# Routed experts in rows rounded up to 128 instead of 256: 36 blocks instead of 39

## The chip, the core and the metric

The kernel runs on one core of a Trainium2 chip. The metric is the device time of one execution, in microseconds; before the change the median of three runs is 1471.96 us (1471.91 to 1472.14). The core's engines each run a program of their own and wait for each other by semaphores: TensorE (PE in the profile, its weight loads PEld), VectorE (DVE), ScalarE (ACT), GpSimd (POOL) and SyncE (SP, which here only starts transfers).

## What is computed

One decoder layer on x of 32 sequences x 128 tokens x 256 features: self-attention, cross-attention, and a mixture of experts, each followed by a residual and a layer norm. The change touches only the mixture of experts:

```python
logits = x_flat @ gate_w.T                       # 4096 tokens, 8 experts
probs = softmax(logits)
top_w, sel = top_k(probs, 2); top_w = top_w / top_w.sum(-1)
h = gelu(einsum('th,ehf->tef', x_flat, W1) + b1) # 256 -> 1024 features
y = einsum('tef,efh->teh', h, W2) + b2           # 1024 -> 256
out = sum over the two chosen experts of top_w * y
out = out + gelu(x_flat @ sW1 + sb1) @ sW2 + sb2 # one expert that all tokens share
```

So 2 x 4096 = 8192 rows (a token with one of its experts) have to go through one of eight experts. How many rows each expert has is known only at run time.

## The kernel before

**Stages.** Attention and routing logits come first (to about 750 us of the span). Then come 55 blocks of two tiles, 256 rows each, in three parts: 10 blocks of the shared expert (part 0), 39 routed blocks (part 1) and 6 more shared blocks (part 2). While part 0 runs, VectorE works out which row of a sorted buffer in device memory, `xs_dram`, each token's two copies go to (`counts_before`, `places`), GpSimd scatters the tokens there by 64 indirect transfers (L778), and ScalarE's queue loads all experts' weights. During part 2 and after it the results are gathered, weighted, added and normalised.

**Why 39 blocks.** The program is fixed before the rows are known, so it provides for the worst case. A block of 256 rows belongs to one expert; each expert's rows are rounded up to whole blocks, which is at most (8192 + 8 x 255) // 256 = 39 blocks. Blocks that turn out empty are computed all the same; their rows carry a target beyond the end of the result buffer and are dropped when they are sent.

**One routed block** (`phase` in each engine's `blocks(part)`). TensorE turns its rows (`turn`, L1615, four transposes), multiplies with W1 (`up`, L1631) and with W2 (`down`, L1638). Values are split into a high and a low half-precision part, so each product takes three passes. `up` makes 8 groups m of 6 matmuls of 256 columns, 48 in all; `down` makes 2 tiles x 8 x 3 = 48. The `down` of a block runs inside the next block: each step m holds 6 matmuls of `up` and 6 of `down`, and the transposes stand after step 1. ScalarE applies GELU with the bias (`hidden`, L942, two calls for each of four banks), VectorE splits the result into its two parts (`split`, L1209 and L1211), copies the block's bias (`bias`, L1202), works out the target rows (`labels_to_rows`, L1369) and adds the second bias to the output (`result`, L1384), and GpSimd sends the rows (L790).

**How the expert is found.** Which expert a block belongs to is read at run time. TensorE and VectorE load its number from memory into a register (`expert_of`, L387; in the loop one packed number for two blocks, L378) and work out the addresses of the weights in the instruction queue: each new weight address costs a register instruction (FUSED_REGOPS in the profile, ISA in the instruction lists below). Four stand among six matmuls of `up`, and four among six of `down` in steps 0 to 3; in steps 4 to 7 `down` uses the same expert's addresses again and has none. Part 1 has three blocks written out, a loop of 17 pairs, and two blocks written out (blocks 37 and 38); a written-out block loads two numbers, its own expert's and that of the block before.

Of the kernel before, what the change touches and what calls it, by code (L numbers as in the profile page):

```python
# [6 lines left out]
I32 = mybir.dt.int32  # L7
# [32 lines left out]
BLOCKS = (TOP * TOKENS + EXPERTS * (ROWS_OF - 1)) // ROWS_OF  # L40
MOST = TOKENS // ROWS_OF
# [36 lines left out]
def decoder(nc, x, ctxT, mask, ln_w, ln_b, qkv_wT, qkv_b, out_wT, out_b, WqT, WkT, WvT, WoT, gate_wT, W1, b1T, W2, b2, out):  # L78
# [6 lines left out]
    with ExitStack() as ctx:  # L85
# [113 lines left out]
        b1_now = two("b1_now", [P, HC])  # L199
# [9 lines left out]
        block_expert = sb("block_expert", [P, BLOCKS], I32)  # L209
        block_expert_f = sb("block_expert_f", [P, BLOCKS])  # L210
        second = two("second", [P, TILES])

        three_experts = sb("three_experts", [P, (BLOCKS - 2) // 2], I32)

# [5 lines left out]
        scan = [sb(f"scan{k}", [P, BATCH, EXPERTS]) for k in range(2)]  # L220
# [9 lines left out]
        full = work[:, :, :].rearrange("p b e -> p (b e)")[:, 0:EXPERTS * MOST].rearrange("p (e k) -> p e k", e=EXPERTS)  # L230
        ends = [sb(f"ends{k}", [P, EXPERTS]) for k in range(2)]
        n_blocks = sb("n_blocks", [P, EXPERTS])
        block_no = sb("block_no", [P, BLOCKS, EXPERTS])
        past = sb("past", [P, BLOCKS, EXPERTS])
        codes = [sb(f"codes{h}", [P, (BLOCKS - 2) // 2]) for h in range(2)]
# [107 lines left out]
        def in_turn(eng, part, phase):  # L343
# [3 lines left out]
            pairs = (count - peeled - 1) // 2 if count > peeled else 0  # L347
# [14 lines left out]
        def with_experts(eng, part, phase):  # L362

            if part != 1:
                def shared(i, half, par):
                    late = part == 2 and isinstance(i, int) and i == 0
                    phase(i, half, par, SHARED, expert_of(eng, BLOCKS - 1) if late else SHARED)
                in_turn(eng, part, shared)
                return
            loaded = []  # L370

            def routed(i, half, par):
                if isinstance(i, int):
                    e = expert_of(eng, i)
                    phase(i, half, par, e, expert_of(eng, i - 1) if i > 0 else SHARED)
                    return
# [287 lines left out]
        def _(pool):  # L664
# [68 lines left out]
            for s in range(2):  # L733
# [5 lines left out]
            pool.iota(steps[:, :, :], pattern=[[0, EXPERTS], [ROWS_OF, MOST]], base=0, channel_multiplier=0,  # L739
                      allow_small_or_imprecise_dtypes=True)  # L740
            pool.iota(block_no[:, :, :], pattern=[[1, BLOCKS], [0, EXPERTS]], base=0, channel_multiplier=0,
                      allow_small_or_imprecise_dtypes=True)
# [71 lines left out]
        def _(act):  # L814
# [118 lines left out]
            def hidden(q, par, b):  # L933
# [23 lines left out]
            def blocks(part):  # L957
                count, before = PARTS_OF[part]

                def phase(i, half, par):  # L960
# [12 lines left out]
                    hidden(q, par, 0)  # L973
                    if not (part == 2 and i == count - 1):
                        x_high(q + 1, 1 - par)
                    for b in range(1, BANKS):
                        hidden(q, par, b)
# [14 lines left out]
        def _(dve):  # L992
# [208 lines left out]
            def bias(par, e):  # L1201
                dve.tensor_scalar(b1_now[par][:, :], b1_all[:, bass.ds(e, 1), :].rearrange("p a m -> p (a m)"), 1.0, None, ALU.mult  # L1202
                                  ).then_inc(b1_ready, 1)
# [53 lines left out]
            def counts_before():  # L1257
# [13 lines left out]
                dve.tensor_reduce(n_blocks[:, :], full[:, :, :], AX.X, ALU.add)  # L1271
                dve.drain()
                dve.tensor_copy(ends[0][:, :], n_blocks[:, :])
                dve.drain()
                end, d = 0, 1
                while d < EXPERTS:
                    dve.tensor_copy(ends[1 - end][:, 0:d], ends[end][:, 0:d])
                    dve.tensor_tensor(ends[1 - end][:, d:], ends[end][:, d:], ends[end][:, 0:EXPERTS - d], ALU.add)
                    dve.drain()
                    end, d = 1 - end, 2 * d  # L1280

# [450 lines left out]
```

## Time and profile before

| | |
|---|---|
| median of three runs | 1471.96 us |
| profiled execution, its own time | 1469.5 us |
| span in the profile, first to last instruction | 1467.8 us |
| PE, DVE, ACT, POOL busy | 89%, 69%, 47%, 32% of the span |
| granted TensorE clock, mean over the span | 0.943 |
| routed blocks (part 1), by the start of their first `up` and that of the first shared `up` after them | 901.4 to 1328.6 us |

The profile's rows name the line, the engine, the operation and what it writes and reads, with shapes in partitions x elements. "x6" is six instructions merged, and the time beside it reaches from the start of the first to the end of the last. An idle time in brackets names what ended it. PEldq and DVEq are the instruction queues of TensorE and VectorE, whose register instructions and loads into registers count as no busy time.

### The profile page before, as it was taken

To read this page: it belongs to the slowest core of one execution; us is meant where nothing else is said; L and a number is where in the kernel's file an instruction comes from. 1 tells how busy PE (TensorE), PEld (TensorE's weight loads), DVE (VectorE), ACT (ScalarE), POOL (GpSimd) and SP (SyncE) were. 2 spreads that over 40 slices of the span, in tenths; PEclk is the share of its full clock that TensorE was granted. 3 is DMA by queue.
4 is the path that set the end of the run, shared out by engine and by line. 5 is a ranking of instruction groups with operands and counts; after the bars stand their busy time and mean duration, and the time that the engine had idled before them with its cause. 6 is when DMAs were issued, how large, how long until landed. Compare 5 with 4: busy or idle time off the path is not lost.

```text
span 1467.8 us, 31853 instructions
## 1 busy us (share of the span) xinstructions
PE 1301.2 (89%) x10688; PEld 977.3 (67%) x10689; DVE 1019.4 (69%) x2123; ACT 696.8 (47%) x1601; POOL 476.5 (32%) x439
## 2 busy tenths in 40 slices
PE   4588999999999999999769687999999999999860
PEld 1355565666566666666448576889899899897650
DVE  4799888888888888885457454666666666665766
ACT  1254566666666666665324332444444444443332
POOL 4434434443454434442005551111121121111222
PEclk7899999999999999999869898999999999999985
DMA  5656333443334333430086861111111111110357
GB/s 184 178 167 178 106 101 98 132 129 109 117 121 132 120 100 98 132 109 12 8 301 232 273 199 61 47 48 44 50 41 44 44 47 44 50 38 27 122 161 230
DMA packets 105217, 162.75 MB, mean 111 GB/s; under 512 B 10301, under 2 KB 84542, under 8 KB 104896
## 3 DMA queue, kind: packets, MB, share of 16 engines
q1 hardware_dynamic: 93984, 128.27, 28.9%
q0 software_dynamic: 6816, 16.86, 3.2%
q10 hardware_dynamic: 4352, 16.78, 3.2%
q8 instruction: 38, 0.62, 0.2%
q14 instruction: 27, 0.22, 0.1%
HBM read 102.47 MB, written 61.23 MB: 112 GB/s over the span
## 4 chain that ended last, share of the span: by engine, by line
PE 46%; issue 22%; DVE 9%; POOLq 8%; POOL 7%; DMA 5%; DVEq 2%; ACT 1%; SPq 0%; ACTq 0%
PE up_psum L1631 16%; PE down_psum L1638 15%; POOLq L714 7%; PE ps_cross L1456 3%; PE ps_self L1456 2%; POOL xs_dram L778 2%; POOL rstd L697 2%; PE xT_psum L1615 2%; DMA xs<-x_dram 2%; PE ps_self L1483 1%; PE ps_cross L1483 1%; DVE piece_max L1144 1%; PE ps_cross L1565 1%; DMA xs_dram<-x_ring,row_of 1%; DVE minus_max L1091 1%
## 5 line engine op out<-in xcount | busy, mean ns | idle before, releaser
L942 ACT ACTIVATE hid<-up_psum,b_now,unscale 128x256 f32<-128x256 f32 x440 | 224.6, 561 | 353.8 <-PE up_psum L1631 320.5
L1638 PE MATMUL down_psum<-w,hid_parts 128*128 x1872 | 255.3, 273 | 0.0
L1631 PE MATMUL up_psum<-xsT,w 128*128 128x256 f16 x1872 | 255.3, 273 | 0.0
L704 POOL TENSOR_TENSOR qk_rn<-qk_ss,minus_half 128x32 f32<-128x32 f32 x32 | 173.8, 5432 | 188.7 <-DVE qk_ss L1060 188.7
L790 POOL DMA_INDIRECT y_dram<-ys,row_of x78 | 77.9, 999 | 377.2 <-DVE ys L1384 374.1
L1638 PEld LDWEIGHTS down_psum<-w,hid_parts 128*128 128x128 f16 x1872 | 183.2, 98 | 21.2
L1631 PEld LDWEIGHTS up_psum<-xsT,w 128*128 x1872 | 183.2, 98 | 20.8
L1209 DVE TENSOR_SCALAR hid_parts<-hid,scale 128x512 f16<-128x512 f32 x220 | 108.9, 495 | 122.6 <-ACT hid L942 122.4
L1211 DVE SCALAR_TENSOR_TENSOR hid_parts<-hid,scale,hid_parts 128x512 f16<-128x512 f32 x220 | 167.7, 762 | 16.6
L866 ACT ACTIVATE S<-ps_cross,minus_max 128x128 f32<-128x128 f32 x512 | 139.2, 387 | 21.4 <-DVE minus_max L1091 21.3
L697 POOL TENSOR_TENSOR rstd<-mv,minus_half 128x1 f32<-128x1 f32 x96 | 54.8, 571 | 247.4 <-DVE mv L1010 247.3
L1638 PE MATMUL down_psum<-w_sh,hid_parts 128*128 128x256 f16 x768 | 113.2, 289 | 18.5 <-DVE ys L1384 14.8
L1631 PE MATMUL up_psum<-xsT,w_sh 128*128 128x256 f16 x768 | 113.4, 289 | 1.6 <-DVE xsT L1197 1.6
L1638 PEld LDWEIGHTS down_psum<-w_sh,hid_parts 128*128 128x128 f16 x768 | 78.7, 104 | 34.2 <-DVE ys L1384 15.9
L1456 PE MATMUL ps_self<-w_qkv,hT 128*128 128x512 f32 (+1 forms) x256 | 94.1, 512 | 2.8 <-ACT hT L832 2.8
L1091 DVE TENSOR_REDUCE minus_max<-ps_cross 128x8 f32<-128x1024 f32 x64 | 78.3, 1224 | 22.5 <-PE ps_cross L1483 20.7
L1631 PEld LDWEIGHTS up_psum<-xsT,w_sh 128*128 128x128 f16 x768 | 80.0, 104 | 15.2 <-DVE xsT L1197 2.0
L1456 PEld LDWEIGHTS ps_self<-w_qkv,hT 128*128 128x128 f32 x256 | 47.2, 194 | 60.1 <-issue 32.5
L1483 PE MATMUL ps_self<-q_diag,kT 64*128 64x512 f32 x256 | 76.0, 671 | 7.9 <-DVE q_diag L1027 6.4
L778 POOL DMA_INDIRECT xs_dram<-x_ring,row_of x64 | 66.7, 1042 | 44.4 <-ACT x_ring L923 19.7
L1565 PEld LDWEIGHTS ps_cross<-ident,S 128*128 128x128 f32 x512 | 58.2, 144 | 31.7 <-ACT S L866 27.9
L841 ACT ACTIVATE E<-ps_self 128x1024 f32<-128x1024 f32 x64 | 65.5, 1023 | 24.1 <-PE ps_self L1483 24.1
(190 smaller groups left out, 2109.2 us busy)
## 6 DMA issues: line engine op xcount, KB each, us to landing
w_piece<-W SPq DMA_DIRECT2D x36, 512.0 KB, 3.9
w_piece<-W SPq DMA_DIRECT2D x48, 384.0 KB, 4.1
w_parts<-w_split SPq DMA_DIRECT2D x48, 384.0 KB, 3.3
w<-w_parts ACTq DMA_DIRECT2D x16, 1024.0 KB, 8.6
xs_dram<-empty SPq DMA_DIRECT2D x12, 903.0 KB, 5.8
xs<-xs_dram SPq DMA_DIRECT2D x39, 258.0 KB, 2.7
y_in<-y_dram SPq DMA_DIRECT2D x16, 512.0 KB, 6.3
x_in<-x SPq DMA_DIRECT2D x32, 128.0 KB, 2.1
```

Of the source, the lines that this page charges most:

```text
L704: pool.tensor_tensor(qk_rn[s][:, :], qk_ss[s][:, :], minus_half[:, :].broadcast_to([P, 2 * HEADS]), ALU.pow).then_inc(units_ready, 1)
L714: pool.drain()
L778: pool.indirect_dma_start(xs_rows, bass.IndirectOffsetOnAxis(place[:, b:b + 1], 0), x2_ring[g][:, :], None).then_inc(scattered[g], 16)
L866: a = act.activation(S[s][:, h, :], ps[:, b, at * P:(at + 1) * P], ACT.Exp, bias=minus_max[s][:, h:h + 1])
L942: a = act.activation(hid[b % 2][:, at, :], up_psum[:, b, at * ROWS_OF:(at + 1) * ROWS_OF], ACT.Gelu, bias=b1_now[par][:, m:m + 1], scale=u ...
L1091: dve.tensor_reduce(minus_max[s][:, :], ps[:, :, :].rearrange("p b (h k) -> p (b h) k", k=P), AX.X, ALU.max, negate=True).then_inc(max_rea ...
L1209: dve.tensor_scalar(hid_parts[par][:, HIGH, ms, :], hid[b % 2][:, :, :], scale[:, 2:3], None, ALU.mult)
L1211: dve.scalar_tensor_tensor(out=hid_parts[par][:, LOW, ms, :], in0=hid[b % 2][:, :, :], scalar=scale[:, 2:3], in1=hid_parts[par][:, HIGH, m ...
L1456: m = pe.matmul(to, lhsT[:, c, :], w[:, c, :], start=(c == 0), stop=(c == DC - 1))
L1483: m = pe.matmul(ps[:, half, :], fixed[rows, c, :], diag[rows, c].rearrange("p h t -> p (h t)"), start=not masked, stop=True)
L1631: t = pe.matmul(up_psum[:, b, at:at + ROWS_OF], w1_of(e, a, c, m), xsT[par][:, x, c, :], start=(k == 0), stop=(k == len(products) - 1))
L1638: d = pe.matmul(down_psum[t][:, 0:DIM], hid_parts[par][:, h, m, t * P:(t + 1) * P], w2_of(e, a, m), start=(m == 0 and k == 0), stop=(m == ...
```

## The change

Each expert's rows are rounded up to tiles of 128 instead of blocks of 256. An expert's tiles are taken in pairs: 32 blocks (`PAIRED` = 8192 / 256) hold one expert's pairs, as before. At most one tile of each expert is left over; the 8 single tiles lie in four mixed blocks (`MIXED`), two tiles of different experts in each. In all 36 blocks (`BLOCKS`), with 32 + 8 = 40 numbers of experts (`ENTRIES`). Where the pairs of all experts would be more than 32, the excess goes to the single tiles.

The loop of part 1 now runs 14 pairs (blocks 3 to 30), block 31 is written out, and blocks 32 to 35 are written out in the mixed form: `up` does each m twice with 128 columns each, with a weight of its own for each half; `hidden` applies GELU to each half with its own bias; `bias`, `result` and `labels_to_rows` take one expert for each tile; and the engines load up to four numbers at a block's start. VectorE's arithmetic on counts and places becomes longer. The buffer `xs_dram` that is cleared during attention shrinks from 84 to 72 tiles.

```diff
-BLOCKS = (TOP * TOKENS + EXPERTS * (ROWS_OF - 1)) // ROWS_OF
-MOST = TOKENS // ROWS_OF
+PAIRED = TOP * TOKENS // ROWS_OF
+MIXED = EXPERTS // TILES
+BLOCKS = PAIRED + MIXED
+ENTRIES = PAIRED + TILES * MIXED
+MOST = TOKENS // P
...
-            pairs = (count - peeled - 1) // 2 if count > peeled else 0
+            looped = PAIRED if part == 1 else count
+            pairs = (looped - peeled - 1) // 2 if looped > peeled else 0
...
+        def experts_of(eng, i):
+            if i < PAIRED:
+                return expert_of(eng, i)
+            return [expert_of(eng, PAIRED + TILES * (i - PAIRED) + t) for t in range(TILES)]
...
                 for at in range(2):
                     m = 2 * b + at
-                    a = act.activation(hid[b % 2][:, at, :], up_psum[:, b, at * ROWS_OF:(at + 1) * ROWS_OF], ACT.Gelu,
-                                       bias=b1_now[par][:, m:m + 1], scale=unscale[:, 0:1])
+                    for t in range(TILES if mixed else 1):
+                        rows = slice(t * P, (t + 1) * P if mixed else ROWS_OF)
+                        a = act.activation(hid[b % 2][:, at, rows], up_psum[:, b, at * ROWS_OF:(at + 1) * ROWS_OF][:, rows], ACT.Gelu,
+                                           bias=b1_now[par][:, t, m:m + 1], scale=unscale[:, 0:1])
...
-                dve.tensor_reduce(n_blocks[:, :], full[:, :, :], AX.X, ALU.add)
-                dve.drain()
-                dve.tensor_copy(ends[0][:, :], n_blocks[:, :])
+                dve.tensor_reduce(ends[0][:, 0, :], full[:, :, :].rearrange("p e (k h) -> p e k h", h=TILES)[:, :, :, TILES - 1], AX.X, ALU.add)
+                dve.tensor_reduce(ends[0][:, 1, :], full[:, :, :], AX.X, ALU.add)
...
+                dve.tensor_scalar(ends[end][:, 0, :], ends[end][:, 0, :], float(PAIRED), None, ALU.min)
+                dve.drain()
+                dve.scalar_tensor_tensor(out=ends[end][:, 1, :], in0=ends[end][:, 0, :], scalar=float(-TILES), in1=ends[end][:, 1, :],
+                                         op0=ALU.mult, op1=ALU.add)
+                dve.drain()
...
-                for k, (c, a, x) in enumerate(products):
-                    t = pe.matmul(up_psum[:, b, at:at + ROWS_OF], w1_of(e, a, c, m), xsT[par][:, x, c, :],
-                                  start=(k == 0), stop=(k == len(products) - 1))
+                n = P if isinstance(e, list) else ROWS_OF
+                for h, one in enumerate(e if isinstance(e, list) else [e]):
+                    for k, (c, a, x) in enumerate(products):
+                        t = pe.matmul(up_psum[:, b, at + h * n:at + (h + 1) * n], w1_of(one, a, c, m), xsT[par][:, x, c, h * n:(h + 1) * n],
+                                      start=(k == 0), stop=(k == len(products) - 1))
```

**TensorE, the start of a written-out routed block.** Before (block 38): the loads of two experts' numbers, then step 0 of `up` in four pieces, then `down` of the block before.

```order
L387 TENSOR_LOAD block_expert
L387 ISA x2
L387 TENSOR_LOAD block_expert
L387 ISA x2
L1631 ISA
L1631 MATMUL up_psum<-xsT,w 128x256 x2
L1631 ISA
L1631 MATMUL up_psum<-xsT,w 128x256
L1631 ISA
L1631 MATMUL up_psum<-xsT,w 128x256 x2
L1631 ISA
L1631 MATMUL up_psum<-xsT,w 128x256
```

After, in a mixed block (block 34), from the last of its four loads on:

```order
L395 TENSOR_LOAD block_expert
L395 ISA x2
L1676 ISA
L1676 MATMUL up_psum<-xsT,w 128x128 x2
L1676 ISA
L1676 MATMUL up_psum<-xsT,w 128x128
L1676 ISA
L1676 MATMUL up_psum<-xsT,w 128x128 x2
L1676 ISA
L1676 MATMUL up_psum<-xsT,w 128x128
L1676 ISA
L1676 MATMUL up_psum<-xsT,w 128x128 x2
```

The same four pieces now stand twice in each step, with 128 columns each, so that a step has 12 matmuls and 8 register instructions of `up` where it had 6 and 4. Blocks 33 to 35 hold 96 register instructions each (64 of `up`, 32 of `down`, since the second tile's expert is another), block 32 holds 80; a paired block holds 48.

**VectorE, the end of `places` before the scatter.** `scan` and `scans` are the running counts, one per token and expert, and `row_of` receives the places. Before:

```order
L1313 TENSOR_TENSOR ends<-ends,n_blocks 128x8
L1315 TENSOR_SCALAR ends<-ends 128x8
L1316 TENSOR_TENSOR scan<-scan,chosen 128x256
L1318 TENSOR_TENSOR scan<-scan,ends 128x256
L1320 TENSOR_TENSOR scan<-scan,logits 128x256
L1323 TENSOR_TENSOR work<-scan,oh 128x256
```

After:

```order
L1341 TENSOR_TENSOR scans<-scans,chosen 128x256
L1343 TENSOR_SCALAR first_row<-ends 128x8
L1344 TENSOR_TENSOR paired_rows<-ends 128x8
L1345 SCALAR_TENSOR_TENSOR leap<-ends 128x8
L1347 TENSOR_TENSOR scans<-scans,logits 128x256
L1349 TENSOR_SCALAR paired_rows<-paired_rows 128x8
L1350 TENSOR_SCALAR leap<-leap 128x8
L1352 TENSOR_TENSOR work<-scans,paired_rows 128x256
L1353 TENSOR_TENSOR scans<-scans,first_row 128x256
L1355 TENSOR_TENSOR work<-work,leap 128x256
L1357 TENSOR_TENSOR scans<-scans,work 128x256
L1360 TENSOR_TENSOR work<-scans,oh 128x256
```

Three more operations on 256 elements stand there, and five more on a few elements (two of them ahead of the rows shown).

## Rows read from the trace of the kernel before

**Rows 1.** The page: shares of the span in the chain, by line.
```profile
PE up_psum L1631 16%; PE down_psum L1638 15%; POOLq L714 7%; PE ps_cross L1456 3%; PE ps_self L1456 2%; POOL xs_dram L778 2%; POOL rstd L697 2%; PE xT_psum L1615 2%; DMA xs<-x_dram 2%; PE ps_self L1483 1%; PE ps_cross L1483 1%; DVE piece_max L1144 1%; PE ps_cross L1565 1%; DMA xs_dram<-x_ring,row_of 1%; DVE minus_max L1091 1%
```

**Rows 2.** Windows: the loop over routed blocks (length, busy us of each engine, clock).
```profile
core 0: us, PE busy (x) PEld busy (x) DVE busy (x) ACT busy (x) POOL busy (x), PEclk, DMA share, GB/s
...
935.00:1305.00 370.00, 370.00 (x3392) 333.19 (x3390) 232.48 (x475) 159.18 (x306) 67.39 (x68) 1.00 0.16 46
```

**Rows 3.** Timeline of TensorE, blocks 37 and 38 (start, length).
```profile
1309.42 0.60 PE L1615 MATMUL xT_psum<-ident,xs 128*128 128x128 f32 x4
...
1316.41 0.82 PE L1631 MATMUL up_psum<-xsT,w 128*128 128x256 f16 x6
1317.06 0.82 PE L1638 MATMUL down_psum<-w,hid_parts 128*128 x6
1317.72 0.82 PE L1631 MATMUL up_psum<-xsT,w 128*128 128x256 f16 x6
...
1320.34 0.60 PE L1615 MATMUL xT_psum<-ident,xs 128*128 128x128 f32 x4
```

**Rows 4.** Register instructions of L1631, then L1638, from 1317.85 to 1322.1 us.
```profile
L1631 PEldq FUSED_REGOPS  x16: 46/46/46, 1318.5 to 1322.0; - x16
...
L1638 PEldq FUSED_REGOPS  x16: 46/46/46, 1317.9 to 1321.6; - x16
```

**Rows 5.** Loads of experts' numbers (L387) at the start of block 38.
```profile
L387 PEldq TENSOR_LOAD <-block_expert x2: 296/299/302, 1315.8 to 1316.4; - x2
...
L387 PEldq SEQ_ASSERT  x2: 18/18/18, 1316.3 to 1317.0; - x2
...
L387 DVEq TENSOR_LOAD <-block_expert x2: 299/300/300, 1317.9 to 1318.6; - x2
```

**Rows 6.** Weight loads by line, and 128-column matmuls in attention (timeline).
```profile
L1631 PEld LDWEIGHTS up_psum<-xsT,w 128*128 x1872 | 183.2, 98 | 20.8
...
L1456 PEld LDWEIGHTS ps_cross<-x1T,w_q 128*128 128x128 f32 x256 | 31.0, 191 | 7.1 <-issue 7.1
...
614.30 1.16 PE L1456 MATMUL ps_cross<-x1T,w_q 128*128 128x128 f32 x8
615.29 0.60 PE L1470 MATMUL ps_cross<-ident,sums 128*128 128x128 f32 x4
```

**Rows 7.** Timeline of VectorE and GpSimd, from the counts to the first scatter.
```profile
767.64 0.29 DVE L1271 TENSOR_REDUCE n_blocks<-work 128x8 f32<-128x128 f32 x1
768.00 0.17 DVE L1273 COPY ends<-n_blocks 128x8 f32<-128x8 f32 x1
768.24 0.15 DVE L1277 COPY ends<-ends 128x1 f32<-128x1 f32 x1
...
771.20 0.42 DVE L1318 TENSOR_TENSOR scan<-scan,ends 128x256 f32<-128x256 f32 x1
771.70 0.43 DVE L1320 TENSOR_TENSOR scan<-scan,logits 128x256 f32<-128x256 f32 x1
...
774.64 0.76 POOL L770 COPY x_ring<-earlier 128x2 f32<-128x2 f32 x4 [10.81 <-DVEq L1329]
```

**Rows 8.** The chain, in order of time: the last of 64 scatters.
```profile
885.51 2.43 DMA xs_dram<-x_ring,row_of
```

**Rows 9.** Timeline of ScalarE in attention: eight calls of 128 elements.
```profile
688.69 2.18 ACT L866 ACTIVATE S<-ps_cross,minus_max 128x128 f32<-128x128 f32 x8 [1.83 <-DVE minus_max L1091]
```

**Rows 10.** An idle time in part 2, and the window after it.
```profile
1369.45 1.12 PE L1638 MATMUL down_psum<-w_sh,hid_parts 128*128 128x256 f16 x6 [2.18 <-DVE ys L1384]
1370.37 1.49 PE L1631 MATMUL up_psum<-xsT,w_sh 128*128 128x256 f16 x6
1371.64 0.64 PE L1638 MATMUL down_psum<-w_sh,hid_parts 128*128 128x256 f16 x2
...
1369.84:1373.25 3.41, 3.41 (x19) 2.54 (x17) 3.17 (x7) 0.00 (x0) 0.00 (x0) 0.50 0.11 38
```

**Rows 11.** Transfers by line: clearing of the sorted buffer (KB each, us to landing).
```profile
xs_dram<-empty SPq DMA_DIRECT2D x12, 903.0 KB, 5.8
```

More of the change, by code:

```diff
@@ L219, in decoder @@
         chosen = sb("chosen", [P, BATCH, EXPERTS])
-        scan = [sb(f"scan{k}", [P, BATCH, EXPERTS]) for k in range(2)]
+        scans = sb("scans", [P, 2 * BATCH * EXPERTS])
+        scan = [scans[:, k * BATCH * EXPERTS:(k + 1) * BATCH * EXPERTS].rearrange("p (b e) -> p b e", e=EXPERTS) for k in range(2)]
         counts = chosen
@@ L229, in decoder @@
         steps = sb("steps", [P, EXPERTS, MOST])
[L230 to L235, printed above, removed]
+        full = work[:, :, :].rearrange("p b e -> p (b e)").rearrange("p (e k) -> p e k", e=EXPERTS)
+        ends = [sb(f"ends{k}", [P, 2, EXPERTS]) for k in range(2)]
+        first_row = sb("first_row", [P, EXPERTS])
+        paired_rows = sb("paired_rows", [P, EXPERTS])
+        leap = sb("leap", [P, EXPERTS])
+        block_no = sb("block_no", [P, ENTRIES, EXPERTS])
+        past = scans[:, 0:ENTRIES * EXPERTS].rearrange("p (n e) -> p n e", e=EXPERTS)
+        codes = [sb(f"codes{h}", [P, (PAIRED - 2) // 2]) for h in range(2)]
         w1 = sb("w1", [P, PARTS, EXPERTS, DC, HID], F16)
@@ L931, in x_high, with hidden @@
                                ACT.Copy, scale=2.0 ** X2_EXP).then_inc(x_high_ready, 1)
-            def hidden(q, par, b):
+            def hidden(q, par, b, mixed):
                 if b == 0:
@@ L972, in phase @@
                         act.wait_ge(places_ready, 1)
-                    hidden(q, par, 0)
+                    mixed = part == 1 and isinstance(i, int) and i >= PAIRED
+                    hidden(q, par, 0, mixed)
                     if not (part == 2 and i == count - 1):
@@ L976, in phase @@
                     for b in range(1, BANKS):
-                        hidden(q, par, b)
+                        hidden(q, par, b, mixed)
                         if part == 0 and LABELS_FROM <= i < LABELS_FROM + BATCH // RING - 1:
@@ L1201, in bias @@
             def bias(par, e):
-                dve.tensor_scalar(b1_now[par][:, :], b1_all[:, bass.ds(e, 1), :].rearrange("p a m -> p (a m)"), 1.0, None, ALU.mult
-                                  ).then_inc(b1_ready, 1)
+                for t, one in enumerate(e if isinstance(e, list) else [e]):
+                    b = dve.tensor_scalar(b1_now[par][:, t, :], b1_all[:, bass.ds(one, 1), :].rearrange("p a m -> p (a m)"), 1.0, None,
+                                          ALU.mult)
+                b.then_inc(b1_ready, 1)
             def split(q, par, b):
@@ L1290, in weights_and_experts @@
                 dve.tensor_tensor(weight2[:, :], weight2[:, :], weight1[:, :], ALU.mult)
[L1292 to L1293 removed]
+                for kind, at, n in ((0, 0, PAIRED), (1, PAIRED, ENTRIES - PAIRED)):
+                    dve.tensor_tensor(past[:, at:at + n, :], block_no[:, at:at + n, :],
+                                      ends[end][:, kind, :].unsqueeze(1).broadcast_to([P, n, EXPERTS]), ALU.is_ge)
                 dve.drain()
```

66 lines of the change are left out of this document (42 added, 24 removed).

## The prediction

> **What bounds the kernel now.** I read the shares of the chain first: the two matrix products of the experts, L1631 and L1638, hold 31% of the span in the chain that ended last, by far the most of any stage [rows 1]. The windows then show what this stage is like. In 370 us of the loop over routed blocks TensorE is busy all the time, at full clock, while VectorE is busy 232.5 us and ScalarE 159.2 us [rows 2]. So the routed stage is TensorE from end to end, and whatever goes off its list there comes off the time.
>
> The timeline gives the price of a block. The transposes of blocks 37 and 38 start at 1309.42 and 1320.34, one block apart: 10.92 us [rows 3]. Six matmuls of 256 columns start 0.655 us apart (1316.41, 1317.06, 1317.72), 0.109 us each [rows 3]; 96 of them are 10.48 us, and the four transposes fill the rest.
>
> TensorE has a second limit that this timeline hides: its instruction queue. At the start of block 38, 32 register instructions pass between 1317.9 and 1322.0 us, 0.13 us each, although one lasts only 46 ns [rows 4]. The matmuls between them, one or two after each, seem to cost nothing further. The loads of experts' numbers also hold the queue: two from 1315.8 to 1317.1, 0.65 us each [rows 5]. Block 38's loads start at 1315.8 and TensorE reaches the block's first matmul at 1317.72 [rows 3, 5], so the queue runs 1.9 us ahead of the array, and the loads are hidden. In a paired block's step there are at most 8 register instructions, 1.04 us, against 1.31 us of matmuls, so the queue catches up again.
>
> **The change part by part.**
>
> *Blocks removed.* Blocks 32 to 38 of before are replaced by four mixed ones: 7 x 10.92 = 76.4 us go. Trip counts are fixed when the program is built, so the removal holds for any data.
>
> *Mixed blocks, by the array.* A step has 12 matmuls of 128 columns and 6 of 256. The trace has no 128-column half-precision matmul with a weight load of its own, so I bound it. It costs at most what the 256-column one costs, 0.109 us, and at least half of that, 0.055 us. What could keep it up is the weight load, which shows 98 ns [rows 6]. But in attention eight full-precision matmuls of 128 columns start within 0.99 us (614.30 to 615.29), 0.12 us each, although each has a weight load of 191 ns [rows 6]: a load's shown length is not its spacing there, which is 0.6 of it. By the same share the half-precision load allows 0.06 us, and I take that. A step is then 12 x 0.06 + 0.655 = 1.37 us.
>
> *Mixed blocks, by the queue.* Blocks 33 to 35 have 12 register instructions per step, 1.56 us, more than the array's 1.37. So the queue decides: 8 x 1.56 + 4 loads x 0.65 = 15.1 us a block. Block 32 has 10 per step and three loads: 10.4 + 1.95 = 12.35. Four blocks: 12.35 + 3 x 15.1 = 57.65 us. The 1.9 us that the queue is ahead at the start come off; it arrives at the shared block with nothing in hand, where two loads, 1.3 us, lie open that were hidden before. That gives 57.0 us, or 19.4 us less than the seven blocks. It hardly depends on the matmul: up to 0.075 us each the queue is the longer one.
>
> A page of the Trainium skill speaks on this, TensorE: Matmul & The Clock Gate, section "Back-to-back issue gap": pairs of weight load and 128-column matmul sustain about 81 ns each. By that the step would be 1.63 us of array, a little over the queue's 1.56, and the four blocks would come out within 1 us of the sum above; no row here shows the pair.
>
> *What hides beside it.* In a mixed block ScalarE makes four calls of 128 elements per bank instead of two of 256; eight such calls take 2.18 us in attention, so four take about 1.2 [rows 9], against 3 us that TensorE gives it per bank. VectorE's queue gets up to four loads, 0.64 us each by the spacing of two [rows 5], where block 38 had two, and some 0.8 us of small operations. It needs 6.9 us per block now (232.5 over 34 blocks [rows 2]), then about 10.3 of 15. Behind its loads stands the split of the last bank of the block before, which `down` needs in step 3; the loads end some 3.3 us into the block, the split 1.3 us later, and step 3's `down` comes after 5.5 us. I cost both at nothing. Six fewer sends on GpSimd lie beside TensorE's work.
>
> *Routing on VectorE, added.* This chain is open: GpSimd's first copy ahead of the scatters ends a wait of 10.81 us for VectorE [rows 7], and the scatters, which last until 885.51, lead to the first routed block [rows 8]. An operation on 256 elements with a drain behind it costs 0.50 us (771.20 to 771.70), one on 8 elements 0.24 (768.00 to 768.24), and a sum over 128 elements 0.36 (767.64 to 768.00) [rows 7]. `places` gets three more large ones, 1.4 us since one has no drain, and five small ones of which most have none, 0.35. In `counts_before` the comparison and the sum run over 256 elements (+0.13 each), a second sum takes the place of a copy, and two small operations with drains come in (0.48): 0.75. Two fragments in `weights_and_experts`, which hold ScalarE's next bias, are 0.1. Together 2.6 us, with bounds of 1.8 (small ones all hidden in the drains) and 4. I take all of it as open, since part 0's blocks, the reloads and the scatters wait for each other in turn.
>
> *Clearing.* The 12 clearing transfers of 903 KB [rows 11] lose a seventh; the chain in attention runs through no transfer of theirs, so 0.
>
> *Sum.* -76.4 + 57.0 + 2.6 = -16.8 us. The profiled execution took 1469.5 us, 1.7 over its span; it would become 1452.7. The median of before lies 2.5 above that execution, so I predict **1455 us**.
>
> **The rivals.**
>
> *A 128-column matmul costs as much as a 256-column one.* For it speaks the 98 ns of a weight load, if the next can only begin when a matmul has begun; against it the 191 ns loads at 0.12 us. Mixed blocks are then bound by the array: 18 matmuls x 0.109 = 1.96 us a step, 16.1 a block with transposes, and 0.7 us of loads uncovered in three of them: 66.5 us. The time falls by 76.4 - 66.5 - 2.6 = 7.3: 1465 us. The Trainium skill has a rule for this rival, TensorE: Matmul & The Clock Gate, section "LDWEIGHTS (loading the stationary operand)": a load takes its columns over 1.2 GHz, about 107 ns for 128. The row's 98 ns is near it; whether the spacing is too, no run here shows yet.
>
> *The queue doesn't hold TensorE.* If register instructions pass faster when the array isn't full, a mixed block is the array alone at the lower bound: 8 x (12 x 0.055 + 0.655) + 0.44 = 11 us, four 44 us, the time 1442 us. Against it: the 0.13 us were taken where the queue was behind, not where it was held back.
>
> *The clock falls: slower.* After 2.18 us of idle time in part 2 the granted clock is 0.50 for the next 3.41 us, and six matmuls then take 1.27 us (1370.37 to 1371.64), 0.212 each [rows 10]. Mixed blocks have idle times of about 2.6 us at their starts, where the loads lie open, and pauses in every step. If the clock stayed low through all four, a step would be 12 x 0.106 + 6 x 0.212 = 2.54 us, a block 21.2, four 84.8: the time rises by 84.8 - 76.4 + 2.6 = 11, to 1483 us. It decides from 73.8 us for the four blocks, 18.4 each. Against it: a single fall of 3.41 us costs little, since the queue then runs ahead and the next loads are hidden; only the last, some 1.4 us, would be left.
>
> *The scatter stage falls out of step.* Its turns wait for each other, and a wait more of up to 8 us could come in: 1463 us.
>
> **How the numbers follow.** Forecast 0.66, matmul dear 0.13, queue free 0.10, scatter 0.06, clock 0.05. The range leaves out the free queue and the low clock and reaches over the rest: 1446 to 1466 us. A measurement of this kernel can tell about 0.2%, 3 us, from no change. All cases but the clock, 0.95, end more than that below 1472; of these I move 0.03 to no change, for two of the dear cases meeting. Faster 0.92, same 0.03, slower 0.05.
>
> **What would show it.** In the profile after: the distance between transposes is 10.92 us up to block 31 and then near 13 to 15; in the mixed blocks TensorE idles for some 2 us at the start, for no engine; its register instructions there stand 0.13 us apart; the first scatter starts 2.6 us later. Equal distances of 0.109 us between 128-column matmuls would show the first rival, a granted clock of 0.50 from block 32 on the third. The prediction is wrong if the four blocks take under 50 or over 66 us.

## The result: 1454.5 us, and the profile after

The changed kernel takes 1454.49 us (median of four runs, 1450.75 to 1459.75) against 1471.93 us for the kernel before, a ratio of 0.9886 with an interval of 0.9852 to 0.992. So it is faster by 17 us (12 to 22). Timed again later beside the experiments it took 1455.81 us against 1470.1, 0.9904 (0.9877 to 0.993), which is 14 us (10 to 18). The forecast was 1455.

The page after, first its busy times, then the shares of the chain by line (answers to the table of before and to [rows 1]; `up` is now L1676, `down` L1683, the transposes L1658):

```profile
PE 1280.4 (88%) x10580; PEld 954.5 (65%) x10581; DVE 1005.2 (69%) x2100; ACT 689.1 (47%) x1606; POOL 468.9 (32%) x434
...
PE up_psum L1676 15%; PE down_psum L1683 14%; POOLq L727 6%; PE ps_cross L1499 4%; PE ps_self L1499 3%; POOL xs_dram L792 2%; PE ps_cross L1526 2%; PE ps_self L1526 2%; DMA xs<-x_dram 2%; PE xT_psum L1658 2%; POOL rstd L710 1%; PE ps_cross L1608 1%; DVE piece_max L1161 1%; PE ps_self L1493 1%; DVE minus_max L1108 1%
```

The two products of the experts held 31% of the chain and hold 29% now; the kernel's shape is unchanged. What changed is seen in the timeline of TensorE, from block 31 to the first shared block behind the mixed ones (start, length, instruction, idle time before it and what ended it; answers to [rows 3]):

```profile
1241.90 0.60 PE L1658 MATMUL xT_psum<-ident,xs 128*128 128x128 f32 x4
...
1252.82 0.60 PE L1658 MATMUL xT_psum<-ident,xs 128*128 128x128 f32 x4
...
1261.66 1.17 PE L1676 MATMUL up_psum<-xsT,w 128*128 128x128 f16 x12 [0.38 <-issue]
...
1265.05 0.60 PE L1658 MATMUL xT_psum<-ident,xs 128*128 128x128 f32 x4
1265.49 0.83 PE L1676 MATMUL up_psum<-xsT,w 128*128 128x128 f16 x12
1266.16 0.82 PE L1683 MATMUL down_psum<-w,hid_parts 128*128 x6
...
1275.13 1.17 PE L1676 MATMUL up_psum<-xsT,w 128*128 128x128 f16 x12 [1.32 <-ACT hid L958]
...
1278.53 0.60 PE L1658 MATMUL xT_psum<-ident,xs 128*128 128x128 f32 x4
...
1290.69 1.46 PE L1676 MATMUL up_psum<-xsT,w 128*128 128x128 f16 x12 [2.48 <-issue]
...
1294.89 0.60 PE L1658 MATMUL xT_psum<-ident,xs 128*128 128x128 f32 x4
...
1306.15 1.12 PE L1676 MATMUL up_psum<-xsT,w 128*128 128x128 f16 x12 [2.38 <-issue]
...
1310.84 0.69 PE L1658 MATMUL xT_psum<-ident,xs 128*128 128x128 f32 x4
...
1320.74 0.81 PE L1676 MATMUL up_psum<-xsT,w_sh 128*128 128x256 f16 x6 [0.94 <-ACT hid L958]
...
1323.35 0.60 PE L1658 MATMUL xT_psum<-ident,xs 128*128 128x128 f32 x4
```

Up to block 31 the transposes are 10.92 us apart, as before. Then come 12.23, 13.48, 16.36, 15.95 and 12.51 us, 70.53 in all; less the one paired distance among them, the four mixed blocks take 59.6 us, where the seven blocks of before took 76.4. Between 1265.49 and 1266.16 twelve matmuls of 128 columns start in 0.67 us, 0.056 each. And each of blocks 33 to 35 begins with TensorE idle.

The windows show the loop and the two stretches in which the clock fell (length, busy us of PE, PEld, DVE, ACT, POOL, granted clock, DMA share, GB/s; answers to [rows 2, 10]):

```profile
945.00:1250.00 305.00, 305.00 (x2797) 274.65 (x2795) 192.45 (x392) 130.40 (x252) 56.12 (x56) 1.00 0.16 48
...
1290.52:1293.93 3.41, 3.24 (x25) 2.86 (x26) 1.45 (x4) 0.00 (x0) 0.00 (x0) 0.50 0.06 20
1307.59:1311.00 3.41, 3.41 (x24) 2.88 (x23) 0.44 (x1) 1.12 (x4) 0.00 (x0) 0.50 0.02 5
```

The instruction queues in block 34, by line: TensorE's loads, the end of VectorE's loads (a SEQ_ASSERT follows each load), then TensorE's register instructions of `up` and of `down` (count, ns of one as least/median/most, first and last start; answers to [rows 4, 5]):

```profile
L395 PEldq TENSOR_LOAD <-block_expert x4: 295/296/310, 1287.8 to 1289.8; - x4
...
L395 DVEq SEQ_ASSERT  x4: 23/23/23, 1288.9 to 1290.8; - x4
...
L1676 PEldq FUSED_REGOPS  x64: 46/46/51, 1290.6 to 1302.7; - x64
...
L1683 PEldq FUSED_REGOPS  x32: 46/46/46, 1291.7 to 1303.2; - x32
```

The four loads hold the queue from 1287.8 to 1290.6, 0.70 us each, and TensorE's next matmul starts at 1290.69, right behind the first register instruction. The 96 register instructions take 1290.6 to 1303.2, 0.13 us each. TensorE waits for its own queue: VectorE's loads, in the second row, run on to 1290.8, past TensorE's start, so nothing that VectorE does behind them can have held it. At block 33 the idle row names ScalarE (`hid`), but the program waits there for the first of the four banks of the block before, which is done long ago; TensorE's own four loads start at 1272.3, and its first register instruction follows at 1275.0, just ahead of the matmul at 1275.13.

**By stage.** The table is read from the starts in the timelines of one profile each: the first transposes of part 0, from there to the first scatter, first to last scatter, the routed stage (first routed `up` to the first shared `up` behind it) and the tail from there to the end of the span. The names from e1 on are those of the experiments below.

| us | part 0 starts | to first scatter | scatters | routed stage | tail |
|---|---|---|---|---|---|
| before | 750.57 | 25.13 | 109.8 | 427.22 | 139.13 |
| before, again | 750.16 | 24.97 | 111.3 | 427.20 | 139.16 |
| changed | 753.12 | 27.55 | 113.1 | 410.54 | 136.99 |
| changed, again | 753.38 | 27.53 | 110.8 | 410.32 | 136.56 |
| e1, fixed experts | 753.98 | 27.39 | 110.0 | 395.06 | 136.20 |
| e2, numbers kept | 750.59 | 27.51 | 109.6 | 403.91 | 136.54 |
| e5, loads ahead | 753.30 | 27.65 | 107.0 | 399.68 | 136.43 |
| e4, before with 36 blocks | 750.39 | 24.99 | 108.3 | 394.50 | 139.78 |
| e3, before, slow places | 751.60 | 30.20 | 110.9 | 427.20 | 137.99 |
| e6, old clearing | 752.96 | 27.62 | 110.9 | 410.23 | 135.59 |
| e7, loads ahead, old clearing | 751.47 | 27.37 | 111.3 | 399.70 | 137.53 |

The routed stage repeats within 0.3 us, and the way to the first scatter within 0.3. The start of part 0 and the scatters scatter by 4 and 6 us, whichever the kernel.

### The profile page after: what moved, and what is told of

It reads as the page before. It is cut to its first block, busy times and chain, and to the rows that moved or that the text cites. A ratio compares the mean times of both kernels' runs of the same rounds, so it can differ in the third digit from the quotient of the medians.

```text
span 1457.7 us, 31542 instructions
## 1 busy us (share of the span) xinstructions
PE 1280.4 (88%) x10580; PEld 954.5 (65%) x10581; DVE 1005.2 (69%) x2100; ACT 689.1 (47%) x1606; POOL 468.9 (32%) x434
## 4 chain that ended last, share of the span: by engine, by line
PE 48%; issue 20%; DVE 9%; POOLq 7%; POOL 7%; DMA 4%; DVEq 2%; ACT 2%; SPq 0%; ACTq 0%
PE up_psum L1676 15%; PE down_psum L1683 14%; POOLq L727 6%; PE ps_cross L1499 4%; PE ps_self L1499 3%; POOL xs_dram L792 2%; PE ps_cross L1526 2%; PE ps_self L1526 2%; DMA xs<-x_dram 2%; PE xT_psum L1658 2%; POOL rstd L710 1%; PE ps_cross L1608 1%; DVE piece_max L1161 1%; PE ps_self L1493 1%; DVE minus_max L1108 1%
## 5 line engine op out<-in xcount | busy, mean ns | idle before, releaser
L958 ACT ACTIVATE hid<-up_psum,b_now,unscale 128x256 f32<-128x256 f32 (+1 forms) x448 | 219.9, 545 | 347.5 <-PE up_psum L1676 307.5
L1676 PE MATMUL up_psum<-xsT,w 128*128 128x256 f16 (+1 forms) x1920 | 240.2, 264 | 6.6 <-issue 5.2
L1683 PE MATMUL down_psum<-w,hid_parts 128*128 x1728 | 237.9, 274 | 0.0
L1676 PEld LDWEIGHTS up_psum<-xsT,w 128*128 x1920 | 177.0, 99 | 27.0 <-issue 7.7
L804 POOL DMA_INDIRECT y_dram<-ys,row_of x72 | 71.9, 999 | 367.1 <-DVE ys L1427 356.9
L1228 DVE TENSOR_SCALAR hid_parts<-hid,scale 128x512 f16<-128x512 f32 x208 | 102.4, 493 | 125.5 <-ACT hid L958 125.4
L1683 PEld LDWEIGHTS down_psum<-w,hid_parts 128*128 128x128 f16 x1728 | 167.6, 98 | 20.7
L1230 DVE SCALAR_TENSOR_TENSOR hid_parts<-hid,scale,hid_parts 128x512 f16<-128x512 f32 x208 | 162.1, 779 | 16.1 <-issue 0.5
L1683 PE MATMUL down_psum<-w_sh,hid_parts 128*128 128x256 f16 x768 | 113.3, 289 | 20.6 <-DVE ys L1427 13.2
L1676 PE MATMUL up_psum<-xsT,w_sh 128*128 128x256 f16 x768 | 114.6, 291 | 2.5 <-DVE xsT L1214 1.6
L1683 PEld LDWEIGHTS down_psum<-w_sh,hid_parts 128*128 128x128 f16 x768 | 79.0, 104 | 37.0 <-DVE ys L1427 14.3
L1499 PE MATMUL ps_self<-w_qkv,hT 128*128 128x512 f32 (+1 forms) x256 | 97.9, 528 | 2.9 <-ACT hT L846 1.8
L1676 PEld LDWEIGHTS up_psum<-xsT,w_sh 128*128 128x128 f16 x768 | 80.1, 105 | 16.7 <-DVE xsT L1214 2.0
```

What stands on the lines that cost most here:

```text
L958: a = act.activation(hid[b % 2][:, at, rows], up_psum[:, b, at * ROWS_OF:(at + 1) * ROWS_OF][:, rows], ACT.Gelu, bias=b1_now[par][:, t, m: ...
L1228: dve.tensor_scalar(hid_parts[par][:, HIGH, ms, :], hid[b % 2][:, :, :], scale[:, 2:3], None, ALU.mult)
L1230: dve.scalar_tensor_tensor(out=hid_parts[par][:, LOW, ms, :], in0=hid[b % 2][:, :, :], scalar=scale[:, 2:3], in1=hid_parts[par][:, HIGH, m ...
L1499: m = pe.matmul(to, lhsT[:, c, :], w[:, c, :], start=(c == 0), stop=(c == DC - 1))
L1676: t = pe.matmul(up_psum[:, b, at + h * n:at + (h + 1) * n], w1_of(one, a, c, m), xsT[par][:, x, c, h * n:(h + 1) * n], start=(k == 0), sto ...
L1683: d = pe.matmul(down_psum[t][:, 0:DIM], hid_parts[par][:, h, m, t * P:(t + 1) * P], w2_of(e[t] if isinstance(e, list) else e, a, m), start ...
```

## The experiments

### What limits a mixed block: e1, e2, e5, beside the changed kernel again

> The changed kernel itself, once more, as the mark for the others. It took 1450.75 to 1459.75 us in four runs, while the kernel before stayed within 1.4 us. If the first profile (the slowest of the four) was an outlier in attention and in the scatter stage, this profile shows the first transposes of part 0 near 750.6 us again and the 64 scatters over about 110 us; the routed stage stays at 410.5 us (first routed up to first shared up after it), since no wait on a transfer lies in it. If both are the change's own, they come out at 753.1 and 113.1 us again. Time by either: 1450 to 1460 us.

Measured: 1455.81 us, 0.9904 (0.9877 to 0.993). The routed stage is 410.32 us, as in the first profile. The scatters took 110.8 us, so the 113.1 of the first profile were its own; part 0 began at 753.38 us once more.

**e1** takes registers and loads out of the mixed blocks:

```diff
-            return [expert_of(eng, PAIRED + TILES * (i - PAIRED) + t) for t in range(TILES)]
+            return [TILES * (i - PAIRED) + t for t in range(TILES)]
...
```

> The changed kernel, but its mixed blocks use experts fixed when the program is built, so that neither loads of numbers nor register instructions of theirs are left on TensorE and VectorE; the arithmetic has the same size (the single tiles go through other experts than they should). Theory, the queue: a mixed block is then the array alone, 8 x (12 x 0.056 + 0.655) + 0.44 = 11.1 us where 128-column matmuls start 0.056 us apart, four blocks 44.5 us in place of 59.6; the two falls of the clock go with the idle times that led to them; about 15 us less than the changed kernel, near 1440 us. Rival, the array: the smaller matmuls with a weight load each, or the clock, hold the mixed blocks at 14 to 16 us by themselves; then this kernel takes what the changed one takes, 1450 to 1460 us. Rival, the other engines: ScalarE's twice as many calls or VectorE's operations are next in line behind the queue, and blocks come out between, 12 to 14 us each, a gain of 4 to 11 us.

Measured: 1439.84 us, 0.9778 (0.975 to 0.9807), 16 us less than the changed kernel. Its timeline of TensorE:

```profile
1259.96 0.60 PE L1658 MATMUL xT_psum<-ident,xs 128*128 128x128 f32 x4
...
1271.00 0.60 PE L1658 MATMUL xT_psum<-ident,xs 128*128 128x128 f32 x4
...
1282.04 0.60 PE L1658 MATMUL xT_psum<-ident,xs 128*128 128x128 f32 x4
...
1285.12 0.83 PE L1676 MATMUL up_psum<-xsT,w 128*128 128x128 f16 x12
1285.79 0.82 PE L1683 MATMUL down_psum<-w,hid_parts 128*128 128x256 f16 x6
1286.45 0.83 PE L1676 MATMUL up_psum<-xsT,w 128*128 128x128 f16 x12
...
1293.07 0.60 PE L1658 MATMUL xT_psum<-ident,xs 128*128 128x128 f32 x4
```

and its window over blocks 32 to 35, from the first transposes to the first shared `up`:

```profile
1259.96:1301.46 41.50, 41.50 (x558) 39.45 (x557) 26.07 (x59) 24.57 (x66) 6.88 (x7) 1.00 0.14 42
```

The mixed blocks are 11.04 us apart, against 11.1 by the theory; TensorE is busy all 41.50 us at full clock, with VectorE and ScalarE at 26 and 25. Nothing but the loads and register instructions stood between the mixed blocks of the changed kernel and the array's own time: neither ScalarE's calls of 128 elements nor VectorE's operations come out behind it. The step of 1.33 us holds twelve matmuls of 128 columns in 0.67 us and six of 256 in 0.66.

**e2** keeps the numbers that the block before has loaded:

```diff
-            return [expert_of(eng, PAIRED + TILES * (i - PAIRED) + t) for t in range(TILES)]
+            known = numbers.setdefault((id(eng), i), [])
+            if not known:
+                known.extend(expert_of(eng, PAIRED + TILES * (i - PAIRED) + t) for t in range(TILES))
+            return known
...
+        numbers = {}
```

> The changed kernel; blocks 33 to 35 and the shared block behind them keep the experts' numbers that the block before has loaded, so that each of the three loads two in place of four and the shared block none. Theory, the queue: each load that goes gives 0.65 us at a block's start, where TensorE idles 2.7 us: 1.3 us less in blocks 33 to 35 and 1.2 at the shared block, about 5 us in all, so that the idle times are 1.4 us; if that no longer brings the clock down, 3 us more. 1446 to 1450 us. Rival: TensorE waits at these starts for the values or rows that VectorE makes, whose own loads are fewer too: then nothing of the idle times goes on TensorE's side alone, and they stay above 2 us, 1453 to 1456 us.

Measured: 1446.72 us, 0.984 (0.9812 to 0.9868), and 6.5 us less in the routed stage than the changed kernel's two profiles. The starts of blocks 34 and 35 and of the shared block in its timeline:

```profile
1281.77 1.15 PE L1681 MATMUL up_psum<-xsT,w 128*128 128x128 f16 x12 [1.05 <-ACT hid L963]
...
1295.57 1.12 PE L1681 MATMUL up_psum<-xsT,w 128*128 128x128 f16 x12 [1.08 <-ACT hid L963]
...
1308.14 0.82 PE L1681 MATMUL up_psum<-xsT,w_sh 128*128 128x256 f16 x6
```

From block 34 to 35 it is 13.80 us, where the changed kernel has 15.46 (1290.69 to 1306.15): 1.66 us less. Not all of it is the two loads, which start 0.70 us apart, 1.4 in all: in e2 the addresses of `down` in block 34 come as 32 ALU_OP of 32 ns in place of 32 FUSED_REGOPS of 46 ns, and the block's 96 such instructions take 12.3 us (1281.7 to 1294.0, where the next loads start) in place of 12.7 (1290.6 to 1303.3). The idle times are 1.1 us in place of 2.4, and the clock is 1.00 in all windows over these blocks. The waits did shrink with the loads. VectorE's loads shrank too, so e2 alone doesn't part the two engines; what speaks against the rival is the order in the changed kernel, where TensorE starts before VectorE's loads end.

**e5** loads all eight numbers ahead, in paired blocks 1 and 2, and keeps them in registers. On TensorE (VectorE likewise, at the end of those blocks):

```diff
-            return [expert_of(eng, PAIRED + TILES * (i - PAIRED) + t) for t in range(TILES)]
+            return numbers[id(eng)][TILES * (i - PAIRED):TILES * (i - PAIRED) + TILES]
...
+                        if part == 1 and static and i in (1, 2) and m >= HC // 2:
+                            load_number(pe, (i - 1) * HC // 2 + m - HC // 2)
```

> The changed kernel; TensorE and VectorE load all eight numbers of the mixed blocks in the paired blocks 1 and 2, where both queues have room, and keep them in registers; the mixed blocks and the shared block behind them load nothing. The register instructions stay. Theory, the queue: a mixed block is 96 x 0.125 = 12.0 us without loads, block 32 10.0 by the queue and 11.1 by the array, some 46 to 47 us for four in place of 59.6, with no idle time over 1 us at the starts and the clock at full speed: 11 to 13 us less, 1441 to 1444 us. Rival, the loads aren't what the queue waits for (its register instructions are slower in a mixed block than in block 38, or the matmuls hold it): 0 to 4 us less. What would upset both: registers held through the loop cost instructions there; then blocks 3 to 30 show more than 10.92 us between transposes.

Measured: 1443.53 us, 0.9822 (0.9799 to 0.9845), 12.3 us less than the changed kernel in the same runs; the routed stage gives 10.7 of them. It beats both kernels, the one before and the changed one. Its timeline of TensorE through blocks 32 to 35:

```profile
1258.84 0.60 PE L1666 MATMUL xT_psum<-ident,xs 128*128 128x128 f32 x4
...
1269.88 0.60 PE L1666 MATMUL xT_psum<-ident,xs 128*128 128x128 f32 x4
...
1271.64 0.83 PE L1684 MATMUL up_psum<-xsT,w 128*128 128x128 f16 x12
...
1272.96 0.83 PE L1684 MATMUL up_psum<-xsT,w 128*128 128x128 f16 x12
...
1277.17 1.09 PE L1684 MATMUL up_psum<-xsT,w 128*128 128x128 f16 x12
...
1278.79 1.05 PE L1684 MATMUL up_psum<-xsT,w 128*128 128x128 f16 x12
...
1282.02 0.60 PE L1666 MATMUL xT_psum<-ident,xs 128*128 128x128 f32 x4
...
1294.48 0.60 PE L1666 MATMUL xT_psum<-ident,xs 128*128 128x128 f32 x4
...
1306.45 0.60 PE L1666 MATMUL xT_psum<-ident,xs 128*128 128x128 f32 x4
```

The distances are 11.04, 12.14, 12.46 and 11.97 us, and the four mixed blocks take 47.6 us (1256.19 to 1303.83), 12.0 less than in the changed kernel. The looped paired blocks keep 10.92, so the registers that are held through the loop cost nothing there. But blocks 1 and 2, which took the loads in, show this:

```profile
919.15 0.60 PE L1666 MATMUL xT_psum<-ident,xs 128*128 128x128 f32 x4
...
930.64 0.60 PE L1666 MATMUL xT_psum<-ident,xs 128*128 128x128 f32 x4
...
942.22 0.60 PE L1666 MATMUL xT_psum<-ident,xs 128*128 128x128 f32 x4
```

They are 11.49 and 11.58 us long in place of 10.92: four loads a block didn't hide there either, and 1.2 of the 12.0 us went back. Within block 33 one sees the queue fall behind: the first steps are 1.32 us apart (1271.64 to 1272.96), the array's own time as in e1, as long as the queue is ahead; later ones are 1.62 (1277.17 to 1278.79), twelve instructions on registers at 0.135 (`down`'s four come as ALU_OP here too, and aren't nearer together). What is left above e1's 11.04, about 3.4 us in three blocks, is the part of the instructions on registers; the loads were the larger one.

### The removal alone, and the routing alone: e4, e3, beside the kernel before again

> The kernel before, once more with a profile, as a second sample of its stages: how far the start of the first transposes of part 0 (750.57 us in the first profile), the length of the 64 scatters (109.8), the last scatter to the first routed up (15.9), the routed stage (427.22, first routed up to first shared up after it) and the tail behind it (139.13) differ between two executions of one kernel. If the stretches around the scatters vary by 2 to 3 us and the routed stage and the tail by less than 0.5, the shorter tail of the changed kernel (136.2 to 137.0 in five profiles of it and its variants) comes from the change, and its longer scatter stage doesn't. Ratio 1.000.

Measured: 1469.55 against 1470.08 us, 1.000 (0.9989 to 1.0011). Routed stage and tail repeat within 0.03 us, the scatters differ by 1.5.

**e4** leaves out three blocks of before:

```diff
-BLOCKS = (TOP * TOKENS + EXPERTS * (ROWS_OF - 1)) // ROWS_OF
+BLOCKS = 36
...
-CLEARED = -(-BLOCKS * TILES // (PAIRS - SPLIT_FROM))
+CLEARED = 7
```

> The kernel before with 36 blocks of one expert in place of 39, so three blocks go and nothing else changes (the clearing stays as it is; the last three blocks' rows are left out where an expert needs them). By the price of a block: 3 x 10.92 = 32.8 us less in the routed stage, 394.5 us, and 1437 to 1440 us. Rival, the blocks hide something (stores, loads of weights, sends) that then comes out: less than 30 us. On the tail behind the routed stage there are two theories. The even number of blocks: 46 blocks stand ahead of the second shared part in place of 49, so another of the two buffers comes first there, as in the changed kernel, and the tail is 136 to 137 us. The mixed blocks (fewer sends, or other distances between them): the tail is then 139 us as before.

Measured: 1435.97 us, 0.9775 (0.9761 to 0.9789). The window over its routed stage:

```profile
899.70:1294.20 394.50, 393.23 (x3603) 353.48 (x3601) 246.95 (x504) 168.21 (x325) 68.85 (x69) 1.00 0.16 47
```

427.2 less 394.5 is 32.7 us for three blocks: a block is worth its 10.92 us, and hides nothing that then comes out. The tail is 139.78 us, so the even number of blocks doesn't shorten it.

**e3** adds ten operations to VectorE's chain:

```diff
+                for _ in range(10):
+                    dve.tensor_tensor(work[:, :, :], scan[at][:, :, :], oh1[:, :, :], ALU.mult)
+                    dve.drain()
```

> The kernel before with ten more operations of VectorE on 256 elements, each with a drain behind it, in the calculation of the places, 10 x 0.50 = 5.0 us of work whose results nobody uses. If the chain to the first scatter is open and all that follows moves with it: first scatter 5.0 us later, 30.1 us after the first transposes of part 0, and 5.0 us longer in all, 1475 to 1477 us. Rival, the scatter stage takes it up (part 0's blocks, reloads and scatters wait for each other, and the scatters' end hangs on part 0): the first scatter is later, the last one is not, 0 to 2 us longer. Rival, it falls out of step: over 8 us longer.

Measured: 1474.27 us, 1.0032 (1.0021 to 1.0043), which by the ratio is 4.7 us more (3.1 to 6.3). GpSimd's first copy ahead of the scatters, from its timeline:

```profile
780.74 0.76 POOL L770 COPY x_ring<-earlier 128x2 f32<-128x2 f32 x4 [15.79 <-DVEq L1332]
```

Its wait for VectorE is 15.79 us, 4.98 more than the 10.81 of [rows 7]: an operation on 256 elements with its drain costs 0.50 there, as read. And most of it reaches the end. The chain is open.

### Does the smaller clearing delay part 0: e6, e7

Part 0 began at 753 to 754 us in four of the first five profiles with the changed routing, and at 750 to 752 in all four of before's kind. The clearing is the part of the change that lies in attention, so both kernels here get its old size; e6 is the changed kernel, e7 that of e5:

```diff
-CLEARED = -(-BLOCKS * TILES // (PAIRS - SPLIT_FROM))
+CLEARED = 7
```

> The changed kernel with the sorted buffer and its clearing left at the size of before, 84 tiles in 12 transfers of 7 (CLEARED = 7). In four of five profiles with the smaller clearing, part 0 began between 753.1 and 754.0 us and once at 750.59; in four profiles of kernels with the clearing of before at 750.2 to 751.6. Theory, clearing: fewer bytes beside attention let its transfers fall otherwise, and part 0 now begins at 750 to 751.6 us; the time falls by some 2.5 us against the changed kernel. Theory, chance: attention begins and ends with stretches at half clock whose place differs from execution to execution; then part 0 begins anywhere from 750 to 754 us, and the time is that of the changed kernel within 2 us.

> The changed kernel with the mixed blocks' numbers loaded ahead, in paired blocks 1 and 2, and the clearing of before (84 tiles). Theory, clearing: part 0 begins at 750 to 751.6 us in place of 753.3, and the time is some 2.5 us under that of the version with the loads ahead and the small clearing (1443.5), 1441 us. Theory, chance: 1442 to 1445 us, and part 0 anywhere from 750 to 754 us. By both the mixed blocks stand 10.95, 11.04, 12.1, 12.5 and 12.0 us apart as in the version with the small clearing, and the routed stage takes 399.7 us.

Measured: e6 1455.36 us, 0.9885 (0.9864 to 0.9907), part 0 at 752.96; e7 1445.02 us, 0.9801 (0.9776 to 0.9827), part 0 at 751.47. Neither is faster than its counterpart with the small clearing (1455.81 and 1443.53 us), and in e6 part 0 begins nearly as late as without the edit (752.96 against 753.12 and 753.38); the 751.47 of e7 alone would fit the clearing as the cause. So a gain from the old clearing wasn't seen, though runs that spread over 7 to 9 us can't exclude one of 2.5. In the windows from 11 to 62 us, early in attention, the granted clock was 0.70 in the profile of before with part 0 at 750.57, and 0.67 in that of e6, but also 0.67 in the second profile of before, whose part 0 began at 750.16. So the early stretches of half clock don't settle it either. Whether the change moves the start of part 0 by some 2 us, or chance does, stays open.

## The prediction, point by point

**Blocks removed: right.** 10.92 us each, by the distances and by e4.

**Mixed blocks, by the array: right.** 0.056 us for a matmul of 128 columns, where I took 0.06 between 0.055 and 0.109. That settles the first rival: the weight load's 98 ns of [rows 6] don't set the spacing. On this the Trainium skill, TensorE: Matmul & The Clock Gate, section "Back-to-back issue gap", states about 81 ns for sustained pairs of load and matmul at this size; e1's twelve pairs in 0.67 us don't agree, and the measurement decides. Its formula for the isolated matmul, 128 / 2.4 + 2.5 = 56 ns, agrees.

**Mixed blocks, by the queue: the mechanism right, the term mis-sized.** I wrote 57.0 us for the four, and they take 59.6, so the stage gives 16.8 us in place of 19.4. That the queue decides is shown by e1, e2 and e5 together. The loads in TensorE's queue, for blocks 32, 33 and 35 and the shared block (block 34's stand above):

```profile
L395 PEldq TENSOR_LOAD <-block_expert x3: 296/305/496, 1259.2 to 1260.5; - x3
...
L395 PEldq TENSOR_LOAD <-block_expert x4: 296/301/310, 1272.3 to 1274.3; - x4
...
L395 PEldq TENSOR_LOAD <-block_expert x4: 296/302/304, 1303.3 to 1305.3; - x4
...
L395 PEldq TENSOR_LOAD <-block_expert x2: 296/296/297, 1319.3 to 1320.0; - x2
```

From one block's loads to the next it is 13.1, 15.5, 15.5 and 16.0 us, where I had 12.35 and three times 15.1. The loads of block 32 start 1.9 us ahead of the array, as forecast. Two sizes were off. A load holds the queue 0.70 us (four from 1287.8 to 1290.6), and I had 0.65 from the spacing of two; over 17 loads this is near 1 us. The register instructions of blocks 32 to 34 take 10.7, 12.8 and 12.7 us, and I had 10.4 and 12.5: 0.8 in all. Those of block 35 take 13.3, another 0.8; there the second fall of the clock stands.

**The clock: as the rival described it, in small.** It fell to 0.50 for 3.41 us after the idle times of 2.48 and 2.38 us, not after the 1.32, and in e2 not after 1.05 and 1.08. Blocks 33 and 34, from first matmul to first matmul, take 15.56 us without a fall (1275.13 to 1290.69) and 15.46 with one (1290.69 to 1306.15): the fall cost nothing, since the queue was the longer limit and ran ahead meanwhile. Block 35 takes 14.59, and with two loads of 0.70 less than the others it should have been 14.1: its fall cost about 0.5 by this estimate, where I had named 1.4. No run has this block of the changed kernel without the fall, so this part is argued and not shown.

**Routing on VectorE: right.** 2.6 us forecast as open. GpSimd's first copy ahead of the scatters, from the timeline of the changed kernel:

```profile
779.61 0.76 POOL L784 COPY x_ring<-earlier 128x2 f32<-128x2 f32 x4 [13.21 <-DVEq L1366]
```

The wait is 13.21 us against the 10.81 of [rows 7], 2.40 more, and the first scatter stands 27.5 us behind part 0's first transposes in place of 25.1. e3 shows that such an addition reaches the end. That the scatter stage might fall out of step wasn't borne out by e3, whose scatters took 110.9 us; it did vary by 6 us over all profiles.

**Clearing at 0: not contradicted.** e6 gives the time of the changed kernel. The transfers shrank, as the list of transfers shows (answer to [rows 11]):

```profile
xs_dram<-empty SPq DMA_DIRECT2D x12, 774.0 KB, 5.1
```

**Missed: the tail.** I had no term for what follows the routed blocks, and it is 2.4 us shorter (136.8 as the mean of two profiles, against 139.1). It lies in one block of part 2, between the transposes at 1358.15 and 1372.92 us in before, and at 1350.44 and 1362.22 after. The windows of before and of after:

```profile
1358.15:1372.92 14.77, 12.59 (x102) 10.55 (x101) 10.38 (x25) 4.30 (x9) 0.81 (x2) 0.90 0.42 134
```

```profile
1350.44:1362.22 11.78, 11.08 (x102) 9.76 (x101) 8.61 (x21) 4.28 (x9) 0.76 (x1) 1.00 0.49 165
```

and TensorE's wait in it, from the timeline of after:

```profile
1360.25 0.83 PE L1683 MATMUL down_psum<-w_sh,hid_parts 128*128 128x256 f16 x6 [0.70 <-DVE ys L1427]
```

The wait was 2.18 us in [rows 10], and the clock fell behind it. Now it is 0.70, and the clock stays at 1.00: the block is 3.0 us shorter, of which the wait gives 1.5 and the clock the rest. VectorE, for which TensorE waits, itself waits for the routed outputs (`y_in`) to come back from memory; its timeline before:

```profile
1365.68 0.88 DVE L1342 SCALAR_TENSOR_TENSOR total<-y_in,weight,sh_in 128x256 f32<-128x256 f32 x2 [2.50 <-DMA y_in<-y_dram]
```

and in the second profile of the changed kernel:

```profile
1353.88 0.88 DVE L1379 SCALAR_TENSOR_TENSOR total<-y_in,weight,sh_in 128x256 f32<-128x256 f32 x2 [1.26 <-DMA y_in<-y_dram]
```

All seven profiles with mixed blocks have 11.4 to 12.1 us there, and the second profile of before has 14.80; but e3, with before's blocks, has 12.54, and e4 13.68. So the mixed blocks aren't needed for it, and why the outputs land sooner stays open.

**The sum.** From the stages that repeat: -16.8 (routed stage) + 2.5 (routing) - 2.4 (tail) = -16.7 us, where I had -19.4 + 2.6 = -16.8. The agreement is better than its parts, and that is luck: 2.6 us too much hoped for from the mixed blocks, and 2.4 us not seen in the tail. The start of part 0 isn't in this sum. It is 2.9 us later in the two profiles of the changed kernel than in the two of before; if that is the change's own, the sum is -13.8 us, which is nearer to the 14 us of the second timing than to the 17 of the first. The runs don't decide it. The start of part 0 and the scatters differ between profiles by several us, and that may be why the changed kernel's four runs spread over 9 us.

## What to carry to other kernels

Before splitting matmuls into smaller ones, count the register instructions and loads that each new address brings into TensorE's queue, and set them against the array's own time per step: here 12 x 0.13 us against 1.33. Loads of such numbers are better placed where the queue has room than in a row at the start of the block that needs them; moving them gave another 10.7 us in the routed stage here, after 1.2 us that they cost where they went. And look at the waits behind the changed stage too: one that became 1.5 us shorter took a fall of the clock with it and gave 3.

## What the runs showed that I had not expected

- A matmul of 128 columns with a weight load of its own starts 0.056 us after the one before, half of the 256-column one's 0.109, although the load shows 98 ns.
- A fall of the clock to 0.50 for 3.41 us cost nothing in block 34, where the queue was the limit (15.46 against 15.56 us).
- Four loads of numbers, added to a paired block whose queue has room on average, still lengthened it by 0.6 us (11.49 and 11.58 us in place of 10.92, e5).
